# An audio tower: three TensorE jobs reworked, and a product of two norms moved from GpSimd to VectorE

## The chip, the cores and the metric

The kernel runs on one core of a Trainium2 chip. The core has a matrix engine (TensorE, PE in the profile), a vector engine (VectorE, DVE), an activation engine (ScalarE, ACT), a general engine (GpSimd, POOL) and a queue engine for transfers (SyncE, SP). Each runs its own list of instructions in order, and semaphores hold them together. The metric is the time of one execution in microseconds (us) on the device; lower is better.

## The reference

128 sequences of 125 frames with 128 features go through five layers. Cut to what is computed:

```python
h = relu(einsum('blfd,fd,fdk->blk', windows8(x), filt, W_k) + b_k)       # 117 tokens, 64 channels
# layer 0, attention: a state space scan over the tokens, 128 states
n = layernorm(h); A = exp(-softplus(n @ Wd + bd)); Bm, C = split(n @ Wbc + bbc)
h = h + (C * scan(A, (1 - A) * Bm * (n @ Wx + bx))) @ Wy + by
# layer 0, ffn: 8 binary experts, every expert whose gate is over one half counts
n = layernorm(h); w = einsum('be,eio->bio', sigmoid(n @ proj_w.T + proj_b) > 0.5, weight)
h = h + einsum('bi,bio->bo', sign(n), sign(w)) * scale
# layer 1, attention: causal sums over cos and sin of key and query phases, 32 of them
n = layernorm(h); kp, qp = phase(n, key weights), phase(n, query weights); v = n @ vw.T + vb
h = h + sum_k(cumsum(cos(kp) * v) * cos(qp) + cumsum(sin(kp) * v) * sin(qp)) / sqrt(positions * 32)
# layer 1, ffn: hidden 256, 8 experts, the likeliest one counts
H = gelu(layernorm(h) @ W1 + b1); p = softmax(H @ Wg + bg)
h = h + max(p) * (H @ Wd[argmax(p)] + bd[argmax(p)])
```

## The kernel before

The 128 sequences are 16 chunks of 8. A chunk has 8 x 117 tokens; in most tiles the tokens of a sequence are the partitions (117) and 8 sequences x 64 channels the columns (512). Where channels are partitions, a chunk is two halves of 64 partitions (four sequences each), with 4 x 117 = 468 columns: that is the form in which turned norms (`xt_hi`, `xt_lo`, the upper and lower part of each number) feed TensorE.

**Front**, per chunk: `frames_hi`/`frames_lo` split the input (L1478 on GpSimd), `conv` (L694), `turn`, norm 1, its turn (`turn1`, L671), the projections x, delta, b, c (L682), the scan on VectorE (L1312), `y` (L715, L718), norm 2, `turn2`, `gates` (L725), and then what sorts the tokens by their pattern of experts: `code`, `alike`, `rank`. `alike` (L745, L753) compares the expert digits of each token with those of all others of its sequence, two sequences (the halves h) for each of four pairs p; each pair is a matmul over 32 rows, on its own 32 rows of the array. The semaphore alike_pair makes a pair wait for the one before.

**Middle**: tokens are sorted in two groups of eight chunks. GpSimd scatters signs to `xs_sorted` in memory (L1494), strips of them are loaded, turned, multiplied by tables of signs, stored, and gathered again (L1503). `xs_sorted` has first to be zeroed (L610), 12 transfers of 256 KB on SyncE's queue.

**Back**, per chunk: gathered rows are added (`h3`, L1351), norm 3, `turn3`, `enc` (L682), `value` (L830, L835), `phase`, `score` (L850), `attend` (L858), norm 4, `turn4`, `up0`/`up1` (L682), `logits_t` (L870), `logits` (L876), the experts' products `down0` to `down3` (L887), picked by VectorE (L1276, L1280), `turn_gate` (L893) and `bias` (L897), which multiplies the turned gates of the chunk by the experts' biases.

A **norm** n is done by three engines: VectorE sums and centres (`xc`, L1102), ScalarE squares (`sq`, L919), VectorE sums the squares (`ss`, L1111), GpSimd raises to the power -1/2 (`rstd`, L1463) and multiplies (`xn`, L1473), TensorE turns the product (L671). Norms 1 and 3 use the set of tiles _a, norms 2 and 4 _b.

The **order** of every engine is made when the kernel is built. Tables (FRONT, BACK, SORT and others) give for each job a name, its assumed cost, what it follows and a due time; `planned()` goes through time and lets each free engine take the job that is ready and has the least due time. `ELSEWHERE` gives jobs to another engine. PSUM is four slots of two banks, which TensorE's jobs take when they are started and the draining job frees.

## Time and profile before

| | us |
|---|---|
| median of 3 runs | 965.69 |
| lowest and highest | 964.54, 966.54 |
| the profiled execution | 962.65 |
| its span, first to last instruction | 960.8 |
| TensorE busy in the span | 807.1 |
| VectorE busy | 619.6 |
| ScalarE busy | 470.8 |
| GpSimd busy | 530.4 |

The rows of the profile stand below in groups. Times are us, a mean of one instruction is in ns. A busy time is the sum of the durations of an engine's instructions; matmuls are pipelined, so the distance between two starts tells more of their cost than the duration of one. L12 is line 12 of the kernel before. Tiles share rooms, and the profile prints the room: `slot` is any PSUM slot, `frames_or_hid_lo` is `frames_lo` in the front and the hidden layer's lower part in the back. The granted clock (PEclk) is TensorE's, as a share of its full speed.

### The profile page before, as it was taken

How to read it: one execution, taken by the hardware profiler on the slowest of the kernel's cores; microseconds unless marked ns; L12 is line 12 of the kernel's file. 1: busy time of each engine (PE TensorE's matmuls, PEld its weight loads, DVE VectorE, ACT ScalarE, POOL GpSimd, SP SyncE). 2: the span in 40 equal slices, each digit the busy share in tenths (PEclk: the TensorE clock that was granted, in tenths of full speed). 3: DMA queues.
4: the chain of work that ended last, by engine and by line, in shares of the span. 5: the costliest groups of instructions: out<-in, count | busy, mean ns of one | idle time of the engine just before them, and what ended most of it. 6: DMA issues, size and time to landing. Idle time of an engine off the chain costs nothing. (4 is left out here: it accounts for less than half of the span.)

```text
span 960.8 us, 16047 instructions
## 1 busy us (share of the span) xinstructions
PE 807.1 (84%) x5868; PEld 610.3 (64%) x5868; DVE 619.6 (64%) x1223; ACT 470.8 (49%) x646; POOL 530.4 (55%) x449
## 2 busy tenths in 40 slices
PE   4878999995889898565957788889999999999985
PEld 3755777784667677445645566656767766666653
DVE  4767787887455324446343535698867888887754
ACT  2444566642335667133733466845554565554520
POOL 5614345447888802778788886865556555322120
PEclk9967899975675677555686969898888899998988
DMA  5251112110000145101000453111001001000000
GB/s 208 83 183 32 42 33 64 32 33 18 20 20 20 45 108 141 49 10 31 11 20 11 104 135 91 26 26 26 18 14 26 24 24 25 11 12 11 11 10 11
DMA packets 27565, 43.67 MB, mean 45 GB/s; under 512 B 7640, under 2 KB 11608, under 8 KB 27336
## 3 DMA queue, kind: packets, MB, share of 16 engines
q1 hardware_dynamic: 19296, 38.77, 13.5%
q0 software_dynamic: 8192, 3.88, 2.5%
q8 instruction: 48, 0.79, 0.4%
q14 instruction: 29, 0.24, 0.1%
HBM read 23.38 MB, written 19.22 MB: 44 GB/s over the span
## 5 line engine op out<-in xcount | busy, mean ns | idle before, releaser
L1503 POOL DMA_INDIRECT yg<-y_sorted,place x128 | 136.1, 1063 | 45.3 <-issue 35.5
L1494 POOL DMA_INDIRECT xs_sorted<-xs,place x128 | 134.7, 1052 | 44.7 <-issue 37.4
L887 PE MATMUL slot<-w_hi,frames_or_hid_hi 128*117 128x512 f32 x256 | 105.6, 413 | 1.2 <-DVE picked L1280 1.2
L1276 DVE COPY_PREDICATED slot<-expert_bit,slot 117x512 f32<-117x512 int32 (+2 forms) x192 | 90.4, 471 | 23.6 <-PE slot L887 19.1
L887 PE MATMUL slot<-w_lo,frames_or_hid_hi 128*117 128x512 f32 x256 | 103.0, 402 | 0.0
L887 PE MATMUL slot<-w_hi,frames_or_hid_lo 128*117 128x512 f32 x256 | 102.5, 401 | 0.0
L1463 POOL TENSOR_TENSOR rstd_b<-ss_b,power 117x8 f32<-117x8 f32 x32 | 54.4, 1700 | 83.9 <-DVE ss_b L1111 80.6
L1463 POOL TENSOR_TENSOR rstd_a<-ss_a,power 117x8 f32<-117x8 f32 x32 | 53.0, 1655 | 76.5 <-DVE ss_a L1111 76.3
L1518 POOL TENSOR_TENSOR h<-h_bias,picked 117x512 f32<-117x512 f32 x16 | 22.4, 1402 | 123.1 <-DVE h_bias L1388 123.1
L694 PE MATMUL slot<-frames_or_hid_hi,taps_hi 128*128 128x472 f32 x128 | 53.3, 417 | 15.5 <-POOL frames_or_hid_lo L1478 13.5
L1052 ACT ACTIVATE frames_or_hid<-slot,kept 128x936 f32<-128x936 f32 x32 | 33.0, 1031 | 67.3 <-PE slot L682 67.3
L1343 DVE TENSOR_TENSOR frames_or_hid_lo<-frames_or_hid,frames_or_hid_hi 128x936 fp32r<-128x936 f32 x32 | 43.9, 1373 | 24.5 <-ACT frames_or_hid_hi L1059 24.5
L887 PEld LDWEIGHTS slot<-w_hi,frames_or_hid_hi 128*117 128x117 f32 x256 | 47.3, 185 | 15.2 <-DVE picked L1280 1.7
L887 PEld LDWEIGHTS slot<-w_hi,frames_or_hid_lo 128*117 128x117 f32 x256 | 46.9, 183 | 13.9
L887 PEld LDWEIGHTS slot<-w_lo,frames_or_hid_hi 128*117 128x117 f32 x256 | 47.4, 185 | 12.6
L682 PE MATMUL slot<-xt_hi_a,w_hi 64*128 64x468 f32 x160 | 45.4, 562 | 7.9 <-DVE xt_lo_a L1115 6.3
L694 PE MATMUL slot<-frames_or_hid_lo,taps_hi 128*128 128x472 f32 x128 | 51.1, 399 | 0.0
L694 PE MATMUL slot<-frames_or_hid_hi,taps_lo 128*128 128x472 f32 x128 | 50.9, 397 | 0.0
L1115 DVE TENSOR_TENSOR xt_lo_b<-slot,xt_hi_b 128x468 fp32r<-128x468 f32 x32 | 20.4, 639 | 40.0 <-ACT xt_hi_b L930 40.0
L1478 POOL TENSOR_TENSOR frames_or_hid_lo<-frames_or_hid,frames_or_hid_hi 128x1000 fp32r<-128x1000 f32 x16 | 37.1, 2324 | 15.1 <-ACT frames_or_hid_hi L938 11.1
L858 PEld LDWEIGHTS slot<-val,state_or_score 117*117 117x117 f32 x256 | 29.8, 195 | 24.3 <-issue 24.3
L858 PE MATMUL slot<-val,state_or_score 117*117 117x65 f32 x256 | 31.8, 281 | 14.1 <-DVE state_or_score L1363 14.1
(213 smaller groups left out, 2133.1 us busy)
## 6 DMA issues: line engine op xcount, KB each, us to landing
...
xs_sorted<-xs,place POOLq DMA_INDIRECT x128, 2.2
```

What stands on the lines that cost most here:

```text
L682: mm = pe.matmul(ps(job, c)[:, h, 0:COLS], w(name)[rows(h), k * P:k * P + P], norm[n][part][rows(h), :], start=(i == 0), stop=(i == 2))
L694: mm = pe.matmul(conv_ps(c)[:, h, :, :], tap[:, f:f + 2, :].rearrange("p f k -> p (f k)"), frame[:, c % 2, h::2, f:f + LEN + 1], start=(n ...
L858: mm = pe.matmul(summed(ps("attend", c))[:, h, p, :], score[0:LEN, h, cols(p)], val[0:LEN, h, p, 0:SUMMED], start=True, stop=True)
L887: mm = pe.matmul(ps(name, c)[0:LEN, i, :], tokens[:, k, s % 2, cols(s // 2)], w("w_down")[:, down], start=(n == 0), stop=(n == 5))
L1052: act.activation(hid[:, k, :, :], halves(ps(name, c)), ACT.Gelu, bias=par("b_up")[:, k:k + 1]).then_inc(drains(name, c), 1)
L1276: dve.copy_predicated(pairs[:, :, :, 0, :], mask, pairs[:, :, :, 1 << k, :]).then_inc(select_dve, 1)
L1343: dve.tensor_tensor(hid_lo[:, k, :, :], hid[:, k, :, :], hid_hi[:, k, :, :].bitcast(F32), ALU.subtract).then_inc(hid_lo_ready, 1)
L1463: pool.tensor_tensor(tok(t["rstd"]), tok(t["ss"]), tok(power), ALU.pow).then_inc(rstd_ready[n], 1)
L1478: pool.tensor_tensor(frames_lo[:, c % 2, :, :], frames[:, c % 2, :, :], frames_hi[:, c % 2, :, :].bitcast(F32), ALU.subtract).then_inc(fra ...
L1494: pool.indirect_dma_start(xs_dram, bass.IndirectOffsetOnAxis(place[0:LEN, q:q + 1], 0), xs[g][0:LEN, k * SEQS + 2 * p + h, :], None).then_ ...
L1503: pool.indirect_dma_start(yg[c % 2][0:LEN, 2 * p + half_, :], None, y_dram[g], bass.IndirectOffsetOnAxis(place[0:LEN, q:q + 1], 0)).then_i ...
L1518: pool.tensor_tensor(tok(h5[c % 2]), tok(h4_bias), tok(picked), ALU.add).then_inc(h5_ready, 1)
```

## The change

*Alike.* The four pairs used the two banks by half (h). Now pair p uses bank p % 2, so two pairs that follow each other write to different banks, and a pair waits only for the one two before it. `rank` reads the new places.

*Value.* The weights stand twice on the diagonal of a 128 x 132 block, so one matmul over all 128 rows gives both halves; 12 matmuls of 132 columns stand in place of 24 of 66 (two at once on the halves).

*Bias.* Two matmuls of 32 rows and 256 columns, in two banks, stand in place of one of 64 rows and 512 columns.

*Norms.* The product `xn` is a job of its own. `ELSEWHERE` gives those of norms 1 and 2 (the front) to VectorE; those of 3 and 4 stay on GpSimd, where other jobs may stand between the power and the product. `normalise` on GpSimd keeps the power alone and waits for the product of the chunk before.

*Sorted rows.* `xs_sorted` exists twice, once for each group, so the second group's scatters don't wait until the first group's strips are loaded. Twice as many zeroing transfers (24) go out on SyncE's queue ahead of the first store of the front.

*Order.* All due times of the tables are new, and some costs, so each engine's order differs in most places. Sizes of groups became a tuple, still 8 and 8 chunks.

```diff
@@ the tables, one row of each (in all rows the due time, the fourth entry, is new)
-    ("PE alike", 1.48, 0, -572.4, "ACT code", ""),
+    ("PE alike", 1.79, 0, 121.1, "ACT code", ""),
-    ("PE value", 2.2, 0, -462.6, "DVE turn3", ""),
+    ("PE value", 1.42, 0, -105.8, "DVE turn3", ""),
-    ("PE bias", 1.29, 0, -771.0, "ACT turn_gate", ""),
+    ("PE bias", 0.8, 0, -417.8, "ACT turn_gate", ""),
-    ("POOL norm2", 2.86, 0, -2384.5, "DVE squared2", "PE turn2 1, ACT signs 1"),
+    ("POOL norm2", 1.78, 0, 117.2, "DVE squared2", "POOL xn2 1"),
+    ("POOL xn2", 1.16, 0, -643.8, "POOL norm2", "PE turn2 1, ACT signs 1"),
...
 ELSEWHERE = {
-    "POOL hid_lo0": ("DVE hid_lo0", 1.17, -666.7, range(0, 16)),
-    "POOL hid_lo1": ("DVE hid_lo1", 1.17, 900.1, range(0, 16)),
+    "POOL hid_lo0": ("DVE hid_lo0", 1.17, 762.6, range(0, 16)),
+    "POOL hid_lo1": ("DVE hid_lo1", 1.39, -384.7, range(0, 16)),
+    "POOL xn1": ("DVE xn1", 0.69, -299.9, range(0, 16)),
+    "POOL xn2": ("DVE xn2", 0.69, 335.6, range(0, 16)),
 }
@@ the product of a norm, for either engine
+        def scaled(eng, n, c):
...
+            eng.tensor_tensor(tok(norm[n]["xn"]), tok(norm[n]["xc"]), over_ch(norm[n]["rstd"]), ALU.mult).then_inc(xn_ready[n], 1)
@@ alike
                     for p in range(PAIRS):
                         r = slice(32 * p, 32 * p + 2 * DIGIT)
-                        if p:
-                            pe.wait_ge(alike_pair, (PAIRS - 1) * c + p)
+                        if p >= 2:
+                            pe.wait_ge(alike_pair, 2 * c + p - 1)
                         for h in (0, 1):
-                            mm = pe.matmul(ps("alike", c)[0:LEN, h, cols(p)], onehots_t[r, c, h, :], onehots_t[r, c, h, :],
-                                           start=False, stop=(p == PAIRS - 1))
-                        if p < PAIRS - 1:
+                            mm = pe.matmul(ps("alike", c)[0:LEN, p % 2, cols(2 * h + p // 2)], onehots_t[r, c, h, :], onehots_t[r, c, h, :],
+                                           start=False, stop=(p >= 2 and h == 1))
+                        if p < 2:
                             mm.then_inc(alike_pair, 1)
@@ value
-                    for p in range(PAIRS):
-                        for part, w in (("hi", hi), ("hi", lo), ("lo", hi)):
-                            for h in (0, 1):
-                                mm = pe.matmul(at[:, h, p, :], norm[3][part][rows(h), cols(p)], w("w_value")[rows(h), :],
-                                               start=False, stop=(p == PAIRS - 1 and part == "lo"))
+                        for q in (0, 1):
+                            for part, w in (("hi", hi), ("hi", lo), ("lo", hi)):
+                                mm = pe.matmul(ps("value", c)[0:LEN, b, q * 2 * SUMMED_EVEN:(q + 1) * 2 * SUMMED_EVEN],
+                                               norm[3][part][:, cols(2 * b + q)], w("w_value"), start=False, stop=(q == 1 and part == "lo"))
@@ bias
-                    pe.matmul(ps("bias", c)[0:LEN, 0, :], gate_t[0:SEQS * EXPERTS, :], par("b_down")[0:SEQS * EXPERTS, :],
-                              start=True, stop=True).then_inc(fills("bias", c), 1)
+                    n = PAIRS * EXPERTS
+                    for b in (0, 1):
+                        mm = pe.matmul(ps("bias", c)[0:LEN, b, 0:PAIRS * CH], gate_t[b * n:(b + 1) * n, :],
+                                       par("b_down")[b * n:(b + 1) * n, b * PAIRS * CH:(b + 1) * PAIRS * CH], start=True, stop=True)
+                    mm.then_inc(fills("bias", c), 1)
@@ scatter
-                    if g == 0:
-                        pool.wait_ge(xs_zeroed, 16 * STRIPS)
+                    if g < 2:
+                        pool.wait_ge(xs_zeroed[g], 16 * BLOCKS // (4 * STRIP))
```

Three places of the order. TensorE in the front, the products of `alike` (`onehots_t` are the digits, as 0 and 1) before:

```order
302 L745 MATMUL slot<-smalls 117x468 [waits slot0_drained,slot2_drained]
303 L745 MATMUL slot<-smalls 117x468
304 L753 MATMUL slot<-onehots_t 117x117 x2
305 L753 MATMUL slot<-onehots_t 117x117 [waits alike_pair]
306 L753 MATMUL slot<-onehots_t 117x117
307 L753 MATMUL slot<-onehots_t 117x117 [waits alike_pair]
308 L753 MATMUL slot<-onehots_t 117x117
309 L753 MATMUL slot<-onehots_t 117x117 [waits alike_pair]
```

and after the change, where the first four run without a wait:

```order
308 L780 MATMUL slot<-smalls 117x468 [waits slot1_drained]
309 L780 MATMUL slot<-smalls 117x468
310 L788 MATMUL slot<-onehots_t 117x117 x4
311 L788 MATMUL slot<-onehots_t 117x117 [waits alike_pair]
312 L788 MATMUL slot<-onehots_t 117x117
313 L788 MATMUL slot<-onehots_t 117x117 [waits alike_pair]
314 L788 MATMUL slot<-onehots_t 117x117
315 L741 MATMUL slot<-kept,conv_t 117x128 [waits slot0_drained,slot3_drained]
```

The waits of a job's first pairs are gone, and the turn of the convolution stands behind the job.

VectorE in the front, from centring norm 1 (L1102) over the scan (L1312) to centring norm 2, before:

```order
163 L1096 TENSOR_REDUCE sum_a0<-h1_or_h3_0 117x8
164 L1102 SCALAR_TENSOR_TENSOR xc_a<-h1_or_h3_0,sum_a0 117x512
165 L1290 TENSOR_TENSOR conv_t<-slot1,odd_or_qphase 64x468 x2
166 L1302 SCALAR_TENSOR_TENSOR drive_or_ang<-slot2,kept,drive_or_ang 128x936
167 L1307 SCALAR_TENSOR_TENSOR drive_or_ang<-th_or_enc,drive_or_ang 128x936
168 L1312 SCALAR_TENSOR_TENSOR state_or_score<-decay_or_phase,drive_or_ang 128x936
169 L1111 TENSOR_REDUCE ss_a<-sq_a 117x8
170 L1317 SCALAR_TENSOR_TENSOR state_or_score<-slot1,kept,state_or_score 128x936
171 L1115 TENSOR_TENSOR xt_lo_b<-slot0,xt_hi_b 128x468
172 L1324 TENSOR_TENSOR sum_b1<-slot1,sum_a1 117x2x4
173 L1325 TENSOR_TENSOR h2_1<-slot1,h1_or_h3_1 117x2x4x64
174 L1102 SCALAR_TENSOR_TENSOR xc_b<-h2_1,sum_b1 117x512
```

and after the change (L1140 is the centring, L1149 the sum of squares, L1352 the scan, L626 the product `xn`):

```order
172 L1134 TENSOR_REDUCE sum_a0<-h1_or_h3_0 117x8
173 L1140 SCALAR_TENSOR_TENSOR xc_a<-h1_or_h3_0,sum_a0 117x512
174 L1342 SCALAR_TENSOR_TENSOR drive_or_ang<-slot1,kept,drive_or_ang 128x936
175 L1149 TENSOR_REDUCE ss_a<-sq_a 117x8
176 L626 TENSOR_TENSOR xn_b<-xc_b,rstd_b 117x512
177 L1347 SCALAR_TENSOR_TENSOR drive_or_ang<-th_or_enc,drive_or_ang 128x936
178 L1352 SCALAR_TENSOR_TENSOR state_or_score<-decay_or_phase,drive_or_ang 128x936
179 L626 TENSOR_TENSOR xn_a<-xc_a,rstd_a 117x512
180 L1153 TENSOR_TENSOR xt_lo_b<-slot2,xt_hi_b 128x468
181 L1357 SCALAR_TENSOR_TENSOR state_or_score<-slot1,kept,state_or_score 128x936
```

The sum of squares of norm 1 moved ahead of the scan, the two products stand before and behind it, and the turned block of norm 2 (`xt_lo_b`) is two places nearer to the scan.

TensorE in the back, from `score` (L850) over `attend` (L858) to `value` (L830, L835), before:

```order
1813 L893 MATMUL slot<-kept,gate 64x117
1814 L850 MATMUL slot<-odd_or_qphase,decay_or_phase 117x117 x8
1815 L671 MATMUL slot<-kept,xn_a 128x117 x4
1816 L897 MATMUL slot<-kept,gate_t 117x512
1817 L858 MATMUL slot<-val,state_or_score 117x65 x8
1818 L830 MATMUL slot<-value_bias,ones_bf 117x264 x2
1819 L835 MATMUL slot<-w_hi,xt_hi_a 117x66 x2
```

and after the change, from `score` (L885) to `value` (L866, L870):

```order
1816 L885 MATMUL slot<-odd_or_qphase,decay_or_phase 117x117 x8
1817 L706 MATMUL slot<-kept,xn_a 128x117 x4
1818 L928 MATMUL slot<-kept,zed_gate 64x117
1819 L717 MATMUL slot<-xt_hi_b,w_hi 128x468 x2
1820 L717 MATMUL slot<-xt_hi_b,w_lo 128x468 x2
1821 L717 MATMUL slot<-xt_lo_b,w_hi 128x468 x2
1822 L935 MATMUL slot<-kept,gate_t 117x256 x2
1823 L893 MATMUL slot<-val,state_or_score 117x65 x8
1824 L717 MATMUL slot<-xt_hi_a,w_hi 128x468 x2
1825 L717 MATMUL slot<-xt_hi_a,w_lo 128x468 x2
1826 L717 MATMUL slot<-xt_lo_a,w_hi 128x468 x2
1827 L866 MATMUL slot<-value_bias,ones_bf 117x264
```

The turn of the gates and `up1` came between `score` and `attend`, and `enc` between `attend` and `value`.

## Rows read from the trace of the kernel before

**Rows 1.** The page: busy time, share of the span and instructions of each engine.

```profile
PE 807.1 (84%) x5868; PEld 610.3 (64%) x5868; DVE 619.6 (64%) x1223; ACT 470.8 (49%) x646; POOL 530.4 (55%) x449
```

**Rows 2.** Windows of the span: length, busy time by engine (instructions), granted clock, DMA share, GB/s.

```profile
100.00:200.00 100.00, 97.36 (x752) 76.64 (x753) 82.36 (x128) 62.33 (x93) 47.16 (x31) 0.96 0.15 46
200.00:400.00 200.00, 165.80 (x1472) 132.76 (x1468) 104.85 (x198) 95.13 (x137) 121.83 (x105) 0.66 0.19 49
400.00:600.00 200.00, 145.39 (x1331) 109.67 (x1331) 95.03 (x232) 94.83 (x126) 159.00 (x146) 0.72 0.21 51
...
650.00:900.00 250.00, 238.90 (x1450) 171.26 (x1449) 200.70 (x423) 135.04 (x183) 114.54 (x98) 0.92 0.07 18
```

**Rows 3.** The same view, one period of the front.

```profile
147.40:163.20 15.80, 15.31 (x124) 11.98 (x123) 13.12 (x21) 10.08 (x16) 7.59 (x6) 1.00 0.16 49
```

**Rows 4.** The same view, two stretches of a back chunk's length.

```profile
710.80:737.20 26.40, 25.48 (x153) 18.07 (x153) 20.00 (x42) 13.49 (x19) 13.96 (x13) 0.87 0.09 22
...
790.00:816.40 26.40, 24.41 (x162) 17.62 (x161) 22.97 (x48) 15.01 (x21) 15.21 (x14) 1.00 0.10 24
```

**Rows 5.** TensorE's timeline around alike: start, duration, instruction; then who waits for L753.

```profile
158.99 1.42 PE L753 MATMUL slot<-onehots_t 32*117 32x117 bf16 x8
160.35 0.62 PE L671 MATMUL slot<-kept,xn_b 117*128 117x117 f32 x4
...
162.58 0.55 PE L761 MATMUL slot<-ones_bf,h_bias 117*117 117x1 bf16 x8
162.99 0.60 PE L671 MATMUL slot<-kept,xn_a 117*128 117x117 f32 x4
...
  PE slot L753: 10.1, 48
```

**Rows 6.** TensorE's timeline around a value job at full clock.

```profile
856.14 0.39 PE L830 MATMUL slot<-value_bias,ones_bf 96*117 96x264 bf16 x2
856.46 0.29 PE L835 MATMUL slot<-w_hi,xt_hi_a 64*117 64x66 f32 x2
...
857.71 0.45 PE L682 MATMUL slot<-xt_hi_a,w_hi 64*128 64x468 f32 x2
858.01 0.38 PE L682 MATMUL slot<-xt_hi_a,w_lo 64*128 64x468 f32 x2
858.22 0.37 PE L682 MATMUL slot<-xt_lo_a,w_hi 64*128 64x468 f32 x2
858.52 0.63 PE L870 MATMUL slot<-frames_or_hid_hi,route_w 128*64 128x468 f32 x2
```

**Rows 7.** The chain that ended last: start, us, what; here the bias.

```profile
929.09 1.10 PE slot L897 x2
```

**Rows 8.** Instructions by line: count, busy, mean ns, then idle before.

```profile
L1473 POOL TENSOR_TENSOR xn_a<-xc_a,rstd_a 117x512 f32<-117x512 f32 x32 | 34.9, 1090 | 2.5
```

**Rows 9.** Timelines: VectorE's centring beside frames_lo, and beside a power.

```profile
35.44 2.35 POOL L1478 TENSOR_TENSOR frames_or_hid_lo<-frames_or_hid,frames_or_hid_hi 128x1000 fp32r<-128x1000 f32 x1
35.59 2.75 DVE L1102 SCALAR_TENSOR_TENSOR xc_a<-h_or_h,sum_a 117x512 f32<-117x512 f32 x1 [0.87 <-POOL xn_a L1473]
...
135.29 1.64 POOL L1463 TENSOR_TENSOR rstd_b<-ss_b,power 117x8 f32<-117x8 f32 x1 [3.15 <-DVE ss_b L1111]
...
135.84 0.69 DVE L1102 SCALAR_TENSOR_TENSOR xc_a<-h_or_h,sum_a 117x512 f32<-117x512 f32 x1
```

**Rows 10.** Waits of 100 to 200 us: who, for whom, us in all, times, longest.

```profile
DVE xt_lo_b L1115 <- ACT xt_hi_b L930: 12.6, 6, 2.1
```

**Rows 11.** SyncE's queue: start, us until the last issue, transfers.

```profile
49.71 8.04 SPq L610 DMA_DIRECT2D xs_sorted<-strip_xt  x12
...
80.06 0.36 SPq L626 DMA_DIRECT2D frames_or_hid<-x_dram  x1
```

**Rows 12.** Waits of TensorE in the whole span.

```profile
PE slot L671 <- POOL xn_b L1473: 20.9, 6, 10.2
```

**Rows 13.** Waits of 600 to 961 us.

```profile
PE slot L858 <- DVE state_or_score L1363: 7.3, 10, 1.0
```

356 lines of the change are left out of this document (195 added, 161 removed), and 97 rows, old and new, of tables (BACK, FRONT).

## The prediction

> **What bounds the kernel now.** I read the page's busy line first, then busy time in windows of the span, then the waits of the stretch in question, then single timelines. The page has TensorE busy for 807 us, 84% of the span, so it bounds the kernel if anything does, but the share is an average over stages [rows 1]. The windows show four [rows 2]. From 100 to 200 us, where only the front runs, TensorE is busy 97 of 100 us at a granted clock of 0.96, so every 0.1 us cut from its jobs there is worth 0.1 us, if nothing else takes over. From 200 to 600 us, where front, sort and first back chunks overlap, TensorE is busy 166 and 145 of 200 us and the clock is 0.66 and 0.72: TensorE waits, and what it saves is partly waited away. From 650 to 900 us, back chunks alone, it is busy 239 of 250 at a clock of 0.92. The last 61 us are the drain of the last chunks.
>
> The front's period is 15.8 us (the same counts of instructions come back in windows of that length); in one window TensorE is busy 15.31 and VectorE 13.12 us [rows 3]. The second number matters most here: two products of 0.7 us go onto VectorE in each such period. In the back a chunk takes some 26.4 us, with TensorE busy 25.48 or 24.41 of them [rows 4].
>
> The sum is made against the profiled execution (962.65 us: a span of 960.8 and 1.85 around it), which is 3.04 us under the median of the runs, 965.69.
>
> **The change part by part.**
>
> *Alike.* Now eight small matmuls follow one another in four pairs, with a wait before the second, third and fourth for the pair just before. The job's products take from 158.99 to 160.35, 1.36 us; eight matmuls without waits (L761) take from 162.58 to 162.99, 0.41 us [rows 5]. The waits sum to 10.1 us in 48, 0.21 each [rows 5]. The difference of the two groups is 0.95, 0.32 for each of three waits. One wait goes for certain; the two that stay are for a pair two back, whose end has come nearer by one pair's distance of 0.1. That gives 0.32 + 2 x 0.1, and I take 0.5 a chunk. Ends: 0.2 (one idle wait) and 0.95 (the two that stay cost nothing).
>
> *Value.* Twelve steps stay twelve steps: now each is two matmuls of 66 columns at once on the two row halves, then one of 128 rows and 132 columns. In the back at full clock the steps start 0.10 us apart, from 856.46 to 857.71, and the two bias matmuls ahead take 0.32 until then [rows 6]. Columns don't set that distance: the 468-column pair of L682 right behind it takes 0.30 and then 0.21 a step [rows 6], so 132 columns would be 0.06 by that. What sets it is there afterwards as well, so a step stays 0.10. Going from matmuls over most rows to pairs on the halves, or back, costs a little less than 0.1: the last step of L682 starts 0.30 before L870, not 0.21 [rows 6], and the bias 0.32 before the first product. The new value job has no such change inside, but enc, still in halves, now stands between attend and value, so there are two around it as before. So 0. The bad end is 0.21 a step, the distance of the 468-column pair: 12 x 0.11 = +1.3 a chunk; the good end is -0.1, where the change before the job hides in a wait.
>
> *Bias.* One job is now two fp32 passes over 512 columns and takes 1.10 us [rows 7]; it becomes two matmuls of 256 columns on different rows and banks. Pairs on two row halves do run at the time of one (L682, [rows 6]), so half, 0.55, is the good end and no gain the other. I take -0.25, the middle.
>
> *Norms.* The products of one set (L1473) cost GpSimd 34.9 us for 32, 1.09 each [rows 8]; the other set's are of the same shape, and the front's 32 of the 64 go to VectorE. A VectorE operation of that shape with two SBUF inputs takes 0.69 us undisturbed (L1102 beside a power, [rows 9]). So GpSimd loses some 35 us and VectorE gains 2 x 0.69 = 1.4 us a front chunk: 13.1 becomes 14.5 of 15.8. GpSimd is busy under half of the front, so its relief there gives nothing by itself. What VectorE has left is 1.3 us a period, and it waits 12.6 us in 6 chunks, 2.1 each, for ScalarE's turned block [rows 10]. With that wait whole, a period is 14.5 + 2.1 = 16.6; with it covered by the new operations, TensorE sets it at 15.8 - 0.5 = 15.3. The new order puts xn_b into the gap behind ss_a and xn_a behind the scan, so the block that ScalarE turns comes later than now. I take 16.3, nearer to the upper end. So the front's seven steady chunks give 7 x 0.5 = **+3.5 us**, ends -3.5 and +5.6; alike's gain there is in it and is given back.
>
> *Alike outside this stretch*, nine chunks: 9 x 0.5 = 4.5, of which TensorE's waiting at 83% busy takes about half: **-2.3**.
>
> *Zeroing.* SyncE's queue issues twelve more transfers ahead of the first store. Twelve took 8.04 us, so +8 us in that queue; the last of them is out at 57.75 and the next load of x comes at 80.06, held by the frames before [rows 11]. With 8 us less of those 22 the load still comes in time. Without that cover it would be 8 us once. The second group's scatters no longer wait for the first group's strips; in the middle TensorE waits 20.9 us for xn_b, 6 times [rows 12], of which at most this is to be had. Against it stands the front, which ends later, and GpSimd, whose queue of scatters and gathers has moved too. I put the middle at 0, ends -10 and +10.
>
> *The back.* The bias gives 0.25 x 12 chunks that run at TensorE's pace = **-3.0**. Then the order: between score and attend TensorE now does turn3 and bias, afterwards turn3, turn_gate, the second up projection and the shorter bias. TensorE waits there 7.3 us for VectorE's score in 10 chunks, 0.7 each [rows 13]. A block of three 0.21-us steps covers it nearly. All idle time of TensorE in such a chunk is 26.4 - 25.48 = 0.9 us, so that is the most; I take 0.6 x 12 = **-7.2**, ends 0 and -11.
>
> Sum: 3.5 - 2.3 - 3.0 - 7.2 = -9.0. 962.65 - 9.0 = 953.65, and 3.04 to the median: **956.7 us**.
>
> **The rivals.**
>
> *A: the new order gives nothing.* Only the reworked jobs count: 3.5 - 2.3 - 3.0 = -1.8 gives 963.9; with the front at its upper end 16.6, 2.1 more, 966.0. For it: the wait for score is only 0.7 us, and the work put in front of attend is missing elsewhere, so another wait of that size may come last. Against it: up1 stands exactly in that gap.
>
> *B: slower, VectorE becomes the front's bound.* A VectorE operation with two SBUF inputs that meets GpSimd's frames_lo is held: 2.75 us instead of 0.69 while L1478 runs [rows 9]. Now frames_lo falls beside operations that read PSUM. Afterwards GpSimd starts it right behind the power of norm 1, 1.6 us after ss_a, and there VectorE has xn_b, L1347 and the scan, all with both inputs in SBUF. One hold of 2.1 a chunk on top of the 16.6 is 18.7; this costs 2.9 x 7 = 20 us, and the chunks behind are later by it: 962.65 + 20.3 - 2.3 - 3.0 + 3.04 = 980.7 without the order's gain in the back and 973.5 with it. It decides as soon as VectorE's busy time and its wait pass 15.8 us a period, which the 1.4 us do alone if the wait is not covered. The Trainium skill's SBUF — State Buffer, section Who interferes with whom, states that a VectorE instruction with two SBUF inputs contends with a GpSimd instruction that reads SBUF. By that every power would hold VectorE as well, and the front would be longer by a further 1.6 us a norm; the trace disagrees for the power, with 0.69 us of L1102 inside 1.64 of L1463 [rows 9], and agrees for frames_lo.
>
> *C: more gain.* In the back the granted clock drops once a chunk: windows of 26.4 us at 0.87 have TensorE busy 25.48, one at 1.00 has 24.41 [rows 4]. If the shorter waits keep the clock up, 1.07 x 10 chunks = 10.7 come on top: 946.0. If the front runs at 15.3 as well, 7 x 1.0 less: 939.0.
>
> *D: alike or value doesn't do what it says.* The waits for pair p-2 cost as much as now, or a value step takes 0.21 us: the latter is 1.3 x 12 = 16 more than the sum gives, 972.3. I give this little, as the rows exclude a bound by columns.
>
> **How the numbers follow.** My forecast 0.45, A 0.17, C 0.18, B 0.15, D 0.05. The range goes from 939, the lower end of C, to 975, which leaves out the worse half of B. The likeliest case alone spans 949.7 (front at 15.3) to 963. A measurement of this kernel can tell about 0.2% (2 us) from no change. Faster by more: the forecast and C, 0.63, and a sliver of A: 0.64. Within it, between 963.8 and 967.6: the rest of A, 0.16. Slower: B and D, 0.20.
>
> **What would show it.** Alike: products of a chunk in about 0.9 us instead of 1.36, with waits only before the third and fourth pair. Value: 12 steps at 0.10, enc ahead of it. Bias: about 0.85. The front: windows of one period with VectorE at 14.5 us and a period of 16.3; under 15.8 the wait for ScalarE was covered, over 17 rival B, which would show as L1352 or L1140 over 2 us beside L1528. The back: a period of 25.5, and the wait of attend for score nearly gone; if it has only moved to logits or enc, rival A. The forecast is wrong if the granted clock in 650 to 900 differs from 0.92 by more than 0.03, or if the first back chunk is later by more than the back wins.

## The result: 918.8 us, five per cent faster, and 38 us beyond the forecast

| | before | after |
|---|---|---|
| median, us | 966.12 | 918.83 |
| lowest and highest | 964.5, 971.8 | 918.4, 920.6 |
| span of the profiled execution | 960.8 | 916.6 |

These are four runs of each kernel. The ratio of the runs is 0.9514, 95% interval 0.9478 to 0.955. The forecast was 956.7 us, with 939 as the lower end. Some runs below fell in a slower state with a lower granted clock, among them two of the four of `after_old_value` (951 and 952 us, and its period in the table is of one of them); the ratios leave them out.

First the page, busy time by engine (answers to [rows 1]), of the changed kernel:

```profile
PE 774.3 (84%) x5708; PEld 594.0 (65%) x5708; DVE 631.9 (69%) x1255; ACT 468.7 (51%) x645; POOL 500.6 (55%) x417
```

TensorE's busy time fell by 33 us, with only 160 records fewer. The three reworked jobs alone, in the old order, have 792.1 us busy (`jobs_in_before` below), 15 less than before. Much of the rest is the clock: busy time counts a matmul at half clock for longer than the same one at full clock. The stages, with the columns of [rows 2], changed kernel:

```profile
100.00:200.00 100.00, 92.96 (x700) 71.93 (x700) 82.92 (x125) 56.78 (x87) 32.97 (x17) 0.94 0.14 41
200.00:400.00 200.00, 164.67 (x1554) 131.64 (x1552) 116.47 (x229) 101.37 (x147) 112.60 (x92) 0.69 0.20 51
400.00:600.00 200.00, 152.44 (x1263) 116.45 (x1267) 107.18 (x247) 103.37 (x136) 164.05 (x151) 0.72 0.20 52
650.00:900.00 250.00, 241.14 (x1478) 177.78 (x1478) 219.47 (x465) 140.90 (x190) 118.11 (x95) 0.98 0.07 20
```

In the front less is done in 100 us than before. In the back the granted clock is 0.98, not 0.92. Where the last job of a chunk's experts, down3, starts on TensorE tells the same (from the starts of L887 and L922):

| start of down3, us | chunk 0 | 2 | 8 | 15 | to the end |
|---|---|---|---|---|---|
| before | 483.5 | 584.3 | 767.6 | 945.6 | 15.2 |
| after | 499.6 | 567.1 | 737.4 | 902.4 | 14.2 |

Chunk 0 is 16.1 us later, chunk 2 is 17.2 us earlier, and from chunk 2 to 15 another 26.0 us are won. With 1.0 in the drain that is the 44.2 us of the span.

One front period, to be held against [rows 3], and two windows of the back against [rows 4]: one of a chunk's length, and the stretch of TensorE from attend through enc, value and logits_t of one chunk.

```profile
180.30:196.60 16.30, 15.04 (x124) 11.80 (x123) 14.27 (x23) 9.76 (x15) 6.01 (x3) 1.00 0.17 48
...
689.80:713.60 23.80, 23.25 (x150) 17.26 (x149) 22.53 (x46) 14.89 (x20) 15.36 (x15) 1.00 0.10 26
...
744.61:750.44 5.83, 5.83 (x47) 4.58 (x45) 5.57 (x8) 3.42 (x5) 1.58 (x2) 1.00 0.15 47
```

The front's period is 16.3 us here with VectorE at 14.3, the two numbers of the forecast. Not every period is that short: the scans of chunks 5 and 6 (L1352) start at 142.1 and 161.6, 19.5 us apart, with the clock at half for 10 us between them. The scan of chunk 9 starts at 211.1 us, 7.6 later than before. The back's period is 23.8 us at a clock of 1.00. Before, the same stretch from attend through logits_t, and the chunk around it, read:

```profile
739.60:767.60 28.00, 27.08 (x160) 19.55 (x159) 22.13 (x46) 14.81 (x20) 15.87 (x15) 0.88 0.10 23
747.85:756.85 9.00, 9.00 (x56) 6.75 (x57) 7.90 (x11) 2.88 (x5) 4.09 (x3) 0.62 0.17 53
```

9.00 us at 0.62 against 5.83 at 1.00, for nearly the same work (value has 12 matmuls in place of 24). TensorE is "busy" in both all the time: the loss doesn't show as idle time.

It didn't happen in every chunk before. TensorE waits 0.7 us ahead of attend in all nine chunks of 650 to 900 us; in six of them the clock falls in the stretch behind, in three it stays at 1.00 and the stretch takes 5.95 us. One of the three, with its attend:

```profile
767.60:793.70 26.10, 24.11 (x160) 17.36 (x159) 22.19 (x46) 14.69 (x20) 14.59 (x13) 1.00 0.09 23
...
775.88 1.82 PE L858 MATMUL slot<-val,state_or_score 117*117 117x65 f32 x16 [0.71 <-DVE state_or_score L1363]
```

Eight chunks of each kernel (5 to 13, from down3 to down3), before and after:

```profile
682.00:899.80 217.80, 207.63 (x1273) 148.62 (x1272) 174.35 (x365) 117.69 (x159) 94.08 (x79) 0.92 0.07 18
666.10:856.20 190.10, 186.51 (x1193) 138.23 (x1192) 177.90 (x369) 118.62 (x159) 102.43 (x82) 1.00 0.08 21
```

From these a chunk went from 27.2 us, 1.27 of them idle, to 23.8 with 0.45 idle. So 0.8 us of the 3.5 are idle time. The mean clock of 0.92 costs 0.08 x 27.2 = 2.2 us by my estimate, and the jobs are 0.5 us shorter (bias 0.40, value 0.14). Together that is the difference.

The reworked jobs on TensorE's timeline, changed kernel, columns as in [rows 5, 6]: alike and rank in the front, then score to value in the back.

```profile
186.25 0.62 PE L706 MATMUL slot<-kept,xn_a 117*128 117x117 f32 x4 [0.60 <-DVE conv_t L1330]
...
187.20 0.73 PE L788 MATMUL slot<-onehots_t 32*117 32x117 bf16 x8
187.86 0.70 PE L741 MATMUL slot<-kept,conv_t 128*117 128x128 f32 x4
...
189.86 0.57 PE L796 MATMUL slot<-ones_bf,h_bias 117*117 117x1 bf16 x8 [0.48 <-ACT h_bias L1022]
```

```profile
743.99 0.69 PE L935 MATMUL slot<-kept,gate_t 32*117 32x256 f32 x4 [0.55 <-ACT gate_t L1112]
744.61 1.85 PE L893 MATMUL slot<-val,state_or_score 117*117 117x65 f32 x16
746.40 0.48 PE L717 MATMUL slot<-xt_hi_a,w_hi 64*128 64x468 f32 x2
...
747.22 0.32 PE L866 MATMUL slot<-value_bias,ones_bf 96*117 96x264 bf16 x1
747.30 0.31 PE L870 MATMUL slot<-w_hi,xt_hi_a 128*117 128x132 f32 x1
747.45 0.27 PE L870 MATMUL slot<-w_lo,xt_hi_a 128*117 128x132 f32 x1
747.55 0.27 PE L870 MATMUL slot<-w_hi,xt_lo_a 128*117 128x132 f32 x1
...
748.65 0.58 PE L905 MATMUL slot<-frames_or_hid_hi,route_w 128*64 128x468 f32 x2
```

Alike's products take 187.20 to 187.86, 0.66 us, where they took 1.36. Bias takes 0.62 until attend starts. In `after_old_bias` below, with the old bias, it is 1.02. Value takes 747.22 to 748.65, 1.43 us, with steps of 0.10; before it was 1.57. No wait of TensorE longer than 0.55 us stands in such a chunk, and that one is followed by bias and attend at full clock.

### The profile page after: what moved, and what is told of

The parts are those of the page before. It is cut to its first block, busy times and chain, and to the rows that moved or that the text cites. A ratio compares the mean times of both kernels' runs of the same rounds, so it can differ in the third digit from the quotient of the medians.

```text
span 916.6 us, 15785 instructions
## 1 busy us (share of the span) xinstructions
PE 774.3 (84%) x5708; PEld 594.0 (65%) x5708; DVE 631.9 (69%) x1255; ACT 468.7 (51%) x645; POOL 500.6 (55%) x417
## 4 chain that ended last, share of the span: by engine, by line
PE 35%; POOL 20%; issue 12%; ACT 4%; DMA 3%; SPq 2%; DVE 1%; POOLq 0%; ACTq 0%; DVEq 0%
PE slot L922 17%; POOL xs_sorted L1545 11%; POOL yg L1554 4%; PE slot L717 3%; PE slot L905 3%; PE slot L893 2%; POOL rstd_a L1523 2%; ACT frames_or_hid L1090 2%; PE slot L870 1%; PE slot L911 1%; DMA staged<-xs_sorted 1%; SPq L685 1%; PE slot L878 1%; DMA y_sorted<-staged 1%; PE slot L935 1%
## 5 line engine op out<-in xcount | busy, mean ns | idle before, releaser
L922 PE MATMUL slot<-w_hi,frames_or_hid_hi 128*117 128x512 f32 x256 | 105.3, 411 | 0.0
L922 PE MATMUL slot<-w_lo,frames_or_hid_hi 128*117 128x512 f32 x256 | 102.1, 399 | 0.0
L922 PE MATMUL slot<-w_hi,frames_or_hid_lo 128*117 128x512 f32 x256 | 101.9, 398 | 0.0
L1523 POOL TENSOR_TENSOR rstd_a<-ss_a,power 117x8 f32<-117x8 f32 x32 | 55.0, 1718 | 53.3 <-DVE ss_a L1149 53.2
L1569 POOL TENSOR_TENSOR h<-h_bias,picked 117x512 f32<-117x512 f32 x16 | 24.7, 1543 | 90.7 <-DVE h_bias L1444 90.6
L922 PEld LDWEIGHTS slot<-w_hi,frames_or_hid_lo 128*117 128x117 f32 x256 | 46.6, 182 | 14.2
L922 PEld LDWEIGHTS slot<-w_hi,frames_or_hid_hi 128*117 128x117 f32 x256 | 46.9, 183 | 13.1 <-issue 0.7
L922 PEld LDWEIGHTS slot<-w_lo,frames_or_hid_hi 128*117 128x117 f32 x256 | 46.7, 183 | 12.2
L706 PE MATMUL slot<-kept,xn_b 117*128 117x117 f32 x128 | 22.4, 306 | 26.0 <-POOL xn_b L626 13.1
L982 ACT ACTIVATE odd_or_qphase<-slot,kept 64x936 f32<-64x936 f32 x16 | 16.6, 1038 | 50.6 <-PE slot L729 50.6
L717 PE MATMUL slot<-xt_hi_a,w_lo 64*128 64x468 f32 x160 | 38.8, 477 | 0.0
```

The source lines that it names most:

```text
L717: mm = pe.matmul(ps(job, c)[:, h, 0:COLS], w(name)[rows(h), k * P:k * P + P], norm[n][part][rows(h), :], start=(i == 0), stop=(i == 2))
L922: mm = pe.matmul(ps(name, c)[0:LEN, i, :], tokens[:, k, s % 2, cols(s // 2)], w("w_down")[:, down], start=(n == 0), stop=(n == 5))
L1523: pool.tensor_tensor(tok(norm[n]["rstd"]), tok(norm[n]["ss"]), tok(power), ALU.pow).then_inc(rstd_ready[n], 1)
L1569: pool.tensor_tensor(tok(h5[c % 2]), tok(h4_bias), tok(picked), ALU.add).then_inc(h5_ready, 1)
```

## The experiments

In the table each time is the median of its runs; the ratio is to the kernel before on the same chip, which was between 961 and 966 us there. "Period" is the mean distance of down3 from chunk 5 to 13 in the profiled execution.

| kernel | us | ratio | interval | period |
|---|---|---|---|---|
| before | 966.1 | 1 | | 27.2 |
| after | 918.8 | 0.951 | 0.948 to 0.955 | 23.8 |
| jobs_in_before | 961.6 | 0.998 | 0.996 to 1.001 | 28.0 |
| fill_in_before | 960.8 | 0.997 | 0.994 to 1.000 | 27.0 |
| fill_rest_in_before | 945.4 | 0.982 | 0.977 to 0.987 | 25.5 |
| jobs_new_back_in_before | 951.2 | 0.989 | 0.985 to 0.992 | 26.2 |
| jobs_full_back_in_before | 929.7 | 0.963 | 0.957 to 0.969 | 24.0 |
| new_mix | 922.3 | 0.958 | 0.953 to 0.964 | 23.9 |
| after_old_jobs | 942.0 | 0.979 | 0.972 to 0.985 | 25.6 |
| after_old_bias | 930.4 | 0.967 | 0.961 to 0.972 | 25.3 |
| after_old_value | 944.2 | 0.966 | 0.956 to 0.977 | 26.9 |
| after_old_back | 973.5 | 1.010 | 1.007 to 1.014 | 29.5 |
| after_old_up1 | 972.3 | 1.011 | 1.007 to 1.015 | 29.4 |
| after_old_enc | 919.1 | 0.956 | 0.951 to 0.960 | 23.9 |
| after_old_logits_t | 939.9 | 0.975 | 0.969 to 0.982 | 26.4 |
| after_xn_pool | 930.1 | 0.964 | 0.957 to 0.970 | 23.8 |
| after_xn_pool_0_7 | 919.2 | 0.953 | 0.947 to 0.959 | 23.8 |
| after_one_xs | 920.9 | 0.950 | 0.942 to 0.959 | 23.8 |
| after_rank_late | 920.7 | 0.955 | 0.949 to 0.962 | 23.8 |
| after_conv_first | 955.4 | 0.991 | 0.985 to 0.997 | 23.8 |

### The jobs, alone and in the new order

The theory was that the three jobs are worth their own length and the order the rest; the rival, that the shorter jobs keep the clock up by themselves. In `jobs_in_before` the kernel before has the new alike, value and bias as in the diff above, the weights' packing with them, and its old tables. `after_old_jobs` has the three edits reversed in the changed kernel.

> The kernel before with the three reworked TensorE jobs and nothing else: its tables, order and GpSimd's products stay. The traces show alike 0.6 us shorter, bias 0.45 and value 0.15 at full clock. Theory 'order': the jobs are worth only their own length, 0.6 in the seven front chunks and 0.6 in twelve back chunks, about 11 us, so near 955 us, and the back still drops to half clock once a chunk. Rival 'jobs': the drops of the clock in the back go with the shorter bias, so each back chunk gains 2 us and more and the time is near 935.

> The changed kernel with its order, but alike, value and bias as before. Theory 'order': the jobs' own length comes back, 918.8 + 11 = 930. Rival 'jobs': the back falls back to 26 us a chunk, and the time is 945 or more.

The jobs alone give 0.2% (0.998), which the interval doesn't tell from nothing; taken out of the new order they cost 23 us. Both theories missed. In the old order the first back chunk came earlier (down3 of chunk 0 at 477.6, 5.9 us earlier), but the back lost it: its period rose from 27.2 to 28.0, with the mean clock of chunks 5 to 13 at 0.88 instead of 0.92. A chunk of it reads (window and TensorE's longest wait, profile of `jobs_in_before`):

```profile
758.30:786.10 27.80, 26.44 (x151) 19.54 (x150) 22.26 (x47) 14.81 (x20) 15.89 (x14) 0.88 0.09 22
```

```profile
766.50 1.99 PE L856 MATMUL slot<-val,state_or_score 117*117 117x65 f32 x16 [1.15 <-DVE state_or_score L1366]
768.29 0.43 PE L829 MATMUL slot<-value_bias,ones_bf 96*117 96x264 bf16 x1
768.36 0.46 PE L833 MATMUL slot<-w_hi,xt_hi_a 128*117 128x132 f32 x1
768.62 0.40 PE L833 MATMUL slot<-w_lo,xt_hi_a 128*117 128x132 f32 x1
768.82 0.40 PE L833 MATMUL slot<-w_hi,xt_lo_a 128*117 128x132 f32 x1
```

What bias became shorter came back as a wait: attend waits 1.15 us for the scores instead of 0.70. Then the new value runs at 0.20 a step, half clock.

Which of the jobs carries it in the new order was asked with one of them as before at a time:

> The changed kernel with bias alone as before (one matmul of 64 rows and 512 columns, two passes). All three jobs as before gave 942 with a back period of 25.6. Theory 'bias': its 0.4 us stand between two waits of TensorE, on the chain to attend, and bring the clock's falls back: 935 to 942. Rival: each job gives its own length, 12 x 0.4 = 5 us, 924.

> The changed kernel with value alone as before (pairs of matmuls on two row halves). Theory 'bias': value gives its own 0.15 us x 12 = 2 us, 919 to 922. Rival 'value': TensorE works on half its rows at a time there, in value and in enc ahead of it, and the clock falls: 930 or more.

Bias costs 11.6 us, more than its own 0.4 x 12 = 5. Neither forecast was met, and the trace shows why it lies between them. From 667 to 788 us a chunk takes 24.2 us, 0.4 more than in the changed kernel; the next three take 27.3. Two windows of it, neighbouring chunks from down3 to down3:

```profile
763.80:788.00 24.20, 23.66 (x149) 17.25 (x148) 22.16 (x47) 14.69 (x20) 13.80 (x11) 1.00 0.09 25
788.00:815.30 27.30, 26.76 (x148) 19.46 (x147) 22.25 (x48) 14.69 (x20) 9.46 (x6) 0.87 0.03 10
```

TensorE's waits are the same in both, as in the changed kernel (0.54 us ahead of bias). What differs is the clock. What value costs is less certain: its runs of 924.5 and 937.5 us are 6 and 19 us over the changed kernel. Both are above the theory's 922, and only one is above the rival's 930. Alike was not tried alone. So a job can be worth more than its length where it decides whether the clock falls, and nothing where the clock falls anyway or the time goes into a wait.

### The order of the back

Two places of TensorE's order in the back were undone, together and apart. This is the edit of `after_old_back`, in the function that makes the orders; `after_old_up1` has only the first three lines of the loop's work, `after_old_enc` only the last. swap() puts a row of jobs in another order where it stands so, and leaves the PSUM slots to the places.

```diff
+    for c in range(2, CHUNKS - 1):
+        a, b, s, t, g, u, h = [("up0", c), ("bias", c - 1), ("score", c + 1), ("turn3", c + 2), ("turn_gate", c - 1), ("up1", c), ("attend", c + 1)]
+        swap("PE", [a, s, t, g, u, b, h], [a, u, g, s, t, b, h])
+        swap("DVE", [s, ("hid_lo0", c)], [("hid_lo0", c), s])
+    for c in range(3, CHUNKS):
+        swap("PE", [("enc", c), ("value", c)], [("value", c), ("enc", c)])
     return order, slot_of
```

> The changed kernel, but in the back TensorE does up1 and turn_gate ahead of score again, value ahead of enc, and VectorE the first hid_lo ahead of score, in the chunks where that order repeats. Theory 'order': a back chunk takes 26 instead of 23.8 us, 11 chunks x 2.3 = 25, near 944. Rival 'jobs': those places cost no more than the 0.7 us wait that I had seen, 8 us at most, near 926.

> The changed kernel with one of the two places of its back undone: TensorE does up1 and turn_gate ahead of score again (VectorE the first hid_lo ahead of score); enc stays ahead of value. Both undone gave 973.5. Theory: this place carries it, since TensorE then waits 1.7 us ahead of bias and the clock falls: 960 to 975. Rival 'enc': it gives only the wait, and the time is 925 to 935.

> The changed kernel with the other place undone: value ahead of enc again. Theory: without a wait of TensorE ahead of it the order of the two changes little, 919 to 925. Rival 'enc': phase and the scores of the next chunk come 1.5 us later in the chain and the period grows by as much: 935 to 945.

The edit with up1, which moves turn_gate and VectorE's first hid_lo too, costs 53 us, the place of enc nothing. `after_old_back` was forecast at 944 or 926 and is at 973.5, slower than the kernel before. TensorE's waits of 640 to 860 us with up1 ahead of score:

```profile
PE slot L948 <- ACT frames_or_hid L1103: 13.8, 8, 1.7
PE slot L898 <- DVE picked L1333: 1.7, 8, 0.2
```

and a chunk of it:

```profile
762.00:792.10 30.10, 28.17 (x151) 20.37 (x150) 21.82 (x47) 14.90 (x20) 17.75 (x16) 0.83 0.09 21
```

and ScalarE's drains ahead of bias (L948, which starts at 770.18):

```profile
768.96 0.25 ACT L1125 ACTIVATE gate_t<-slot 64x117 f32<-64x117 f32 x1
769.11 1.03 ACT L1103 ACTIVATE frames_or_hid<-slot,kept 128x936 f32<-128x936 f32 x1
```

The turned gates, which bias reads, are there at 769.21. Bias still waits for the PSUM slot of up1: TensorE now fills it earlier, but ScalarE, whose list the edit leaves as it is, drains it only behind turn3 and turn_gate. The wait is 1.7 us a chunk and the chunk is 6.3 longer; from attend to phase TensorE takes 9.95 us at a clock of 0.54. So these 53 us are not what the place of up1 is worth. The kernel before had up1 there too, but its ScalarE drained up1 ahead of turn3. They are the price of an order changed on two engines and not on the third.

A third place is on ScalarE alone: the drain of logits_t stands ahead of the squares of norm 3 in the changed kernel. `after_old_logits_t` undoes that:

```diff
+        swap("ACT", [("logits_t", c - 2), ("squares3", c + 1)], [("squares3", c + 1), ("logits_t", c - 2)])
```

> The changed kernel with one place of ScalarE's order undone: in the back, squares3 ahead of the drain of logits_t. That delays the drain by 0.64 us and makes logits wait. Theory 'every place of the chain is needed': TensorE waits 0.6 us and more a chunk, and the period grows from 23.8 to 24.5 or, if the clock falls, to 26: 927 to 945. Rival: the drain has slack, 918 to 920.

It costs 21 us and the period is 26.4. TensorE waits 12.5 us in 8 chunks for that drain, and after it down0 runs at half clock for most of its length (4.43 us until the next job instead of 2.88):

```profile
PE slot L922 <- ACT odd_or_qphase L1115: 12.5, 8, 1.7
PE slot L946 <- ACT gate_t L1123: 4.9, 9, 0.5
```

The counterpart is the kernel before, with the jobs, and with these places changed to what the new order has: first score ahead of turn_gate and up1 and enc ahead of value (with VectorE's and ScalarE's order to match), then also logits_t ahead of squares3, and turn4 behind down1 (v, q and e are value of a chunk, the squares of norm 4 of the chunk before it, and enc of the chunk; the rest is as above):

```diff
+        swap("PE", [a, u, g, s, t, b, h], [a, s, g, t, u, b, h])
+        swap("DVE", [("hid_lo0", c), s], [s, ("hid_lo0", c)])
+        swap("ACT", [g, u, t], [t, g, u])
+        swap("PE", [v, e], [e, v])
+        swap("ACT", [v, q, e], [e, v, q])
+        swap("ACT", [("squares3", c + 1), ("logits_t", c - 2)], [("logits_t", c - 2), ("squares3", c + 1)])
+        for eng in ("PE", "DVE"):
+            swap(eng, [("turn4", c), ("down1", c - 1)], [("down1", c - 1), ("turn4", c)])
```

> The kernel before with the three reworked jobs and, in the back, the order of the changed kernel in nine or ten chunks: TensorE does score before turn_gate and up1, and enc before value; VectorE takes score before the first hid_lo, ScalarE turn3 and enc earlier. The front, its norms and the middle keep their order. Theory 'back order and jobs together': a back chunk takes 24 us instead of 27.9, so some 30 us less than the 961.6 of the jobs alone: 930 to 937. Rival: the gain needs the other new places as well (front, middle, GpSimd), and the time is 950 or more.

> As the kernel before with the reworked jobs and the back's order (951.2), and with the two places more at which TensorE still waited there: ScalarE drains logits_t ahead of squares3 (logits waited 1.05 to 1.54 us for it), and TensorE and VectorE do turn4 behind down1. Theory 'chain of places': with all of them the back has no wait over 0.6 us and takes 24 us a chunk instead of 26.2, 10 to 11 chunks: 925 to 932. Rival: the wait moves on once more, to GpSimd's norms or to VectorE, and 942 or more is measured.

The first five lines bring 10 us and miss the expectation, since logits then waits 1.54 us for ScalarE; with the last three the time is 929.7 and the period 24.0. So a handful of neighbouring jobs exchanged in the old order, on every engine that they touch, is worth 32 of the 47 us once the three jobs are in (961.6 to 929.7).

### The clock or the wait

A filled wait tells them apart. `fill_in_before` adds to the kernel before matmuls that nobody reads, in the 0.7 us in which TensorE waits for attend's scores:

```diff
                 elif name == "bias":
+                    for k in range(6):
+                        pe.matmul(ps("bias", c)[0:LEN, 1, 0:PAIRS * SUMMED_EVEN], ones_bf[0:96, 0:LEN], value_bias[:, :, :].rearrange("p s c -> p (s c)"),
+                                  start=True, stop=True)
                     wait_drained(pe, "turn_gate", c)
```

> The kernel before with six bf16 matmuls of 264 columns added ahead of each bias job, into the half of its slot that it doesn't use; nobody reads them. They are 0.7 us of work for TensorE in the stretch where it otherwise waits 0.7 us for attend's scores, before the granted clock falls. Theory 'clock': the wait brings on the fall to half clock, which stretches attend, value, enc and logits_t; with the wait filled the clock stays, a back chunk takes 25 instead of 27 us, and the time falls by 15 to 30 us, to 935 to 950, although TensorE does more. Rival 'waits only': the fall is not due to that wait, nothing is won and up to 12 x 0.5 us are lost: 963 to 970.

The time is the same within its interval, near the forecast of neither side, but the stretch in question changed completely. Its clock from attend through logits_t (to be read against 9.00 us at 0.62 above), and the waits of TensorE in 640 to 860 us:

```profile
738.10:766.00 27.90, 26.37 (x167) 19.02 (x166) 23.58 (x49) 14.69 (x20) 17.32 (x16) 0.94 0.10 23
746.30:752.54 6.24, 5.99 (x56) 4.55 (x57) 6.10 (x9) 2.38 (x4) 2.29 (x2) 1.00 0.13 42
```

```profile
PE slot L876 <- ACT odd_or_qphase L1069: 8.5, 8, 1.1
PE slot L843 <- ACT th_or_enc L1020: 2.0, 8, 0.3
```

So the fall of the clock there needs that wait: with it the clock fell in six of nine chunks, and with useless work in its place in none of nine; attend, value, enc and logits_t run at full clock, and 2.8 us are won in a chunk where it had fallen. Most of that comes back at once, at the next place: logits now waits 1.1 us for ScalarE, and in four of the nine chunks the clock falls there, one job later. Over chunks 5 to 13 the mean clock rises from 0.92 to 0.97, while a chunk has 0.7 us more work and 0.2 more waiting. With that place and turn4's mended too, and nothing else:

> The kernel before with the added matmuls ahead of bias, and with the two places at which TensorE waited next mended (ScalarE drains logits_t ahead of squares3; turn4 behind down1 on TensorE and VectorE). The three jobs, up1, enc and value stay as before, and TensorE does 0.7 us a chunk more than before. Theory 'clock': it is the fall of the clock behind a wait that costs, so filling the wait is nearly as good as removing it: a back chunk takes 24.9 instead of 27.0 us and the time is 935 to 945. Rival: the filled wait leaves the chain to attend as long as it was, and 955 or more is measured.

945.4 us and windows of 25.2 us at 1.00, just outside the range expected. The old jobs, in the old order but for those two places, with 0.7 us more work a chunk, are 1.8% faster than before. The rest to 24.0 I put to the jobs' own length (0.5) and to the added work, in place of which the new order has up1; no run splits it. What the two places give without the added matmuls was not run either.

```profile
732.50:757.70 25.20, 24.69 (x166) 17.93 (x165) 22.76 (x47) 14.73 (x20) 15.93 (x15) 1.00 0.10 25
```

The Trainium skill's TensorE: Matmul & The Clock Gate, section A second HAM failure mode: psum-queue depth-cycling, says that frequent short idle moments between groups of matmuls let the clock swing between its two levels, 1.2 and 2.4 GHz. The runs here agree for idle moments of 0.7 to 1.7 us, once a chunk, though not each time: behind the 0.7 us the clock fell in six of nine chunks.

### The norms' products, the sorted rows and the front

`after_xn_pool` puts the products of norms 1 and 2 back on GpSimd, right behind their powers; `after_xn_pool_0_7` does it in the first eight chunks only.

```diff
+    for c in range(CHUNKS):
+        for n in ("1", "2"):
+            order["DVE"].remove(("xn" + n, c))
+            order["POOL"].insert(order["POOL"].index(("norm" + n, c)) + (3 if (n, c) == ("2", 10) else 1), ("xn" + n, c))
```

> The changed kernel with the products of norms 1 and 2 on GpSimd again, each right behind its power (one two places later, for the dependencies); all else keeps its order. Theory 'GpSimd bounds the middle': between 400 and 600 us GpSimd is busy 80% of the time, so 2 x 1.07 us for each of the last six or seven front chunks, 15 us, come back, less 3.5 in the steady front, whose period falls from 16.3 to 15.8: near 930. Rival: GpSimd waits there for other things, and the time is 912 to 920.

> The changed kernel with the products of norms 1 and 2 on GpSimd in chunks 0 to 7 only, which are done before the scatters begin; chunks 8 to 15 keep them on VectorE. On GpSimd in all chunks they cost 11 us. Theory 'GpSimd bounds the middle': 918 to 921, the loss stems from chunks 8 to 15. Rival 'front': half or more of the loss, 925 to 930.

In all chunks they cost 11.3 us, in the first eight nothing. Both times the forecast is met, but the sum behind the first isn't: the 3.5 us that it gave back to the front, with a period of 15.8, didn't come. The gain is thus in the middle, where the products of chunks 8 to 15 stood in GpSimd's queue between scatters and gathers. TensorE's waits for them from 240 to 500 us, products on GpSimd:

```profile
PE slot L710 <- POOL xn_b L630: 18.9, 3, 12.6
PE slot L710 <- POOL xn_a L630: 17.5, 3, 10.5
```

and in the changed kernel:

```profile
PE slot L706 <- DVE xn_b L626: 12.9, 2, 12.3
PE slot L706 <- DVE xn_a L626: 8.4, 2, 5.4
...
PE slot L706 <- POOL xn_b L626: 4.1, 1, 4.1
...
PE slot L706 <- POOL xn_a L626: 1.4, 1, 1.4
```

36.4 against 26.8, 9.6 us apart. The front's period at full clock is 16.3 us in both, though VectorE is busy 13.5 with the products on GpSimd and 14.3 without. So VectorE's load doesn't set it. Nor does the length of alike set the 15.8 of the old order: with alike 0.7 us shorter in `jobs_in_before`, the scans of chunks 5 and 8 start at 137.2 and 184.9, still 15.9 us a chunk.

I took the two waits of TensorE in a period, 0.60 ahead of turn1 and 0.48 ahead of rank, for its cause, and moved one job each:

```diff
+        swap("PE", [("x", c), ("rank", c - 3), ("b", c)], [("x", c), ("b", c), ("rank", c - 3)])
+        swap("DVE", [("gates", c - 5), ("conv", c)], [("conv", c), ("gates", c - 5)])
```

> The changed kernel with rank one job later in TensorE's order of the front (behind the projection b, not ahead of it), in nine chunks. There TensorE waits 0.48 us for ScalarE's drain of alike. Theory 'the front's period of 16.3 is made of two waits of TensorE', not by VectorE's load: 15.8 then, 9 x 0.5 = 4 us less at the end of the front, 914 to 916 in all. Rival 'VectorE bounds the front': the period stays at 16.3 and the time at 918 to 920.

> The changed kernel with one place of VectorE's order changed in the front: the drain of conv stands ahead of the gates, not behind them. In the trace TensorE waits 0.6 us a period for that drain, and rank one job later left the period at 16.3. Theory 'a ring of conv, its drain behind the gates, turn1': the period falls to 15.8 or less, 914 to 918 in all. Rival 'VectorE's load': it stays at 16.3.

The first changes nothing: the wait for alike is gone, but turn2 then waits 0.4 us. The second, expected at 914 to 918 or unchanged, costs 37 us: the front's period becomes 22.7 us. Code then waits 2.6 us for the one-hot digits, and what follows runs at half clock:

```profile
152.50:174.90 22.40, 19.73 (x124) 14.95 (x122) 15.14 (x23) 9.18 (x15) 4.88 (x4) 0.75 0.11 34
```

```profile
163.90 0.36 PE L780 MATMUL slot<-smalls,onehots 117*128 117x117 bf16 x2 [2.61 <-DVE onehots L1185]
164.19 0.23 PE L784 MATMUL slot<-onehots 117*32 117x16 bf16 x8
164.35 1.04 PE L718 MATMUL slot<-kept,xn_a 117*128 117x117 f32 x4
```

What sets 16.3 is therefore still open: neither VectorE's load nor rank's place does. That the clock can be lost in the front by a swap of two neighbours is shown.

`after_one_xs` goes back to one xs_sorted and 12 zeroing transfers, with the second group's scatters waiting for the first group's strips:

> The changed kernel with one xs_sorted for both groups again: 12 zeroing transfers instead of 24, and the second group's scatters wait until the first group's strips are loaded. In the trace those strips are in at 376 us and the scatters of the second group start at 444. Theory: neither the transfers nor the wait are on the path, 916 to 921. Rival: the loads of x and the stores behind the zeroing are late in the changed kernel, and 912 to 915 is measured.

920.9, no difference that its runs (909 to 921) tell: neither the doubled tensor nor its transfers counts.

`new_mix` joins the front and middle of before to the new back: the changed kernel's code with the orders of `jobs_full_back_in_before` written out, and the products of norms 1 and 2 from chunk 7 on taken to VectorE.

> The best back and the best front together: the changed kernel's code, with every engine's order taken from the kernel before with the reworked jobs and the new back (929.7), and with the products of norms 1 and 2 on VectorE from chunk 7 on, each put where its power had ended in the trace of that kernel. Theory 'GpSimd bounds the middle': the 18 products taken off GpSimd give 5 to 11 us here too, 918 to 925, since the front there is 20 us earlier but waits for GpSimd. Rival: VectorE's order was made without them and they come in its way: 930 or more.

It is as expected, 0.958, against 0.963 for the kernel that it was made from; the intervals overlap, so GpSimd's relief in a second order is likely and not shown. No version here beats the changed kernel.

## Why the prediction was wrong

**Direction and jobs.** Faster was right, and so were some of the places: the front's period of 16.3 us at full clock, VectorE's 14.3 us in it (14.5 forecast), the hidden zeroing, value's step of 0.10. Alike was mis-sized a little: its products take 0.66 us, 0.7 shorter, where I took 0.5 and gave up to 0.95. Bias takes 0.62, shorter by 0.40 and not 0.25, near its good end. Value I put at 0 with -0.1 as the good end, and it is 0.14 shorter, as the two matmuls with ones ahead of its products take less. One of my signs of being wrong came up: the clock of 650 to 900 us is 0.98, more than 0.03 from 0.92.

**The step that failed most: the back's bound of 0.9 us.** I wrote that all idle time of TensorE in a back chunk is 26.4 - 25.48 = 0.9 us, "so that is the most". The back gave 3.5 us a chunk (27.2 to 23.8). Busy time isn't work: in the same [rows 4] stood a clock of 0.87, and the stretch behind the wait took 9.0 us at 0.62 where the same matmuls take 5.95 at 1.00. So the wait of 0.7 us cost 0.7 + 3.05 us in that chunk, and the clock fell in six of nine. The sum had no term for this; it is some 2.2 of the 3.5 us by the estimate above. The fill experiment shows the link: same order, same wait filled, clock 1.00. The length was misread as well: the window of 26.4 us at 0.87 holds 153 matmul records, a chunk has 160, and the chunk there takes 28.0 us, the mean one 27.2.

**Rival C was the right mechanism, priced too low and given 0.18.** It took 1.07 us a chunk from a window at 1.00 and had the clock as something on top. That window (790.00:816.40) had a clock of 1.00 and still 26.4 us, since waits of 1.1 us on logits and 0.7 on attend stood in it. Only the clock, the waits and the shorter jobs together give 23.8. That several waits have to go together is also what `jobs_in_before` (0.998) and `fill_in_before` (0.997) show: each saves its microseconds and gets most of them back at the next place.

**Rival A.** It feared that another wait would come last, and with one change alone that is what happens. Its 963.9 is near the 961.6 of the jobs without the new order. But it was meant as the new order giving nothing, and that is refuted by 32 us.

**GpSimd's relief at zero: wrong by 11 us.** I read it in the front, where it is indeed nothing (`after_xn_pool_0_7`), and put the middle at 0 with ends of -10 and +10. The row was there: TensorE waited 20.9 us for xn_b [rows 12], and GpSimd was busy 159 of 200 us [rows 2]. I charged it against the later front; the first back chunk was indeed 16.1 us later, and this was made up before chunk 2.

**The front: right period, wrong cause, and a term too small.** I derived 16.3 from VectorE's load plus its wait of 2.1 us for ScalarE's turned block. That wait is gone in the changed kernel (180 to 212 us), and with the products on GpSimd the period is 16.3 too, so meeting the number was luck. (The turned block, xt_lo_b, stands one place nearer to the scan in VectorE's list after the change, not two.) The term of +3.5 us took it for every chunk; with one period of 19.5 us and slower first ones the front is 7.6 us behind at the scan of chunk 9, beyond the worse end of 5.6. Rival B didn't occur: GpSimd starts frames_lo at 184.78, beside VectorE's drain of conv, and no operation of VectorE was held. What is held is the power itself, and only a little:

```profile
176.86 2.02 POOL L1523 TENSOR_TENSOR rstd_a<-ss_a,power 117x8 f32<-117x8 f32 x1 [2.35 <-DVE ss_a L1149]
184.78 2.37 POOL L1528 TENSOR_TENSOR frames_or_hid_lo<-frames_or_hid,frames_or_hid_hi 128x1000 fp32r<-128x1000 f32 x1 [5.90 <-ACT frames_or_hid_hi L977]
189.19 1.64 POOL L1523 TENSOR_TENSOR rstd_b<-ss_b,power 117x8 f32<-117x8 f32 x1 [2.05 <-DVE ss_b L1149]
```

rstd_a, which starts while VectorE multiplies xn_b, takes 2.02 us, and rstd_b 1.64. The product that needs rstd_a starts at 180.49, behind the scan, 1.6 us after rstd_a is done, so that product doesn't wait for the 0.4 us.

**The sum by steps.** Forecast: front +3.5, alike elsewhere -2.3, bias -3.0, order of the back -7.2, middle 0. Measured by runs: jobs in the old order about -1.4 (not told from nothing), back's order with them -32, the rest of the order and the norms -11. The last part lies ahead of the steady back: at chunk 2 the changed kernel is 10.7 us ahead of `jobs_full_back_in_before` (567.1 against 577.8), at chunk 15 11.7. How much of it is the products alone is not shown; they are worth 11 us in the changed order.
